# Graph layer and routed feed-forward on one core: the last five tiles of both network stages as three and two, constants and tail products at another place

**Trace summary.** How to read it: one execution, slowest core, us unless ns; L and a number is a source line. 1 busy time by engine, 2 the same in 40 slices (tenths; PEclk the granted TensorE clock), 3 DMA queues, 4 the chain that set the end, 5 groups by cost and what they waited for, 6 DMA issues and landing times.

```text
span 1209.7 us, 15753 instructions
## 1 busy us (share of the span) xinstructions
PE 1033.7 (85%) x4561; PEld 769.1 (64%) x4561; DVE 1011.3 (84%) x2405; ACT 485.1 (40%) x1439; POOL 464.5 (38%) x344
## 2 busy tenths in 40 slices
PE   3287799999978384379999999999999986899996
PEld 1154456656545362157888888888888872588885
DVE  6899999999999999858898888988888557575672
ACT  3556577778842152022332233332233323233430
POOL 0088830888200002376466444565441000223411
PEclk9698899999996787589999999999999966699997
DMA  9899999999988999433344433343331130111100
GB/s 314 307 318 370 343 353 363 354 367 365 337 320 325 407 414 343 188 98 103 97 153 130 130 123 102 125 152 123 127 111 46 46 100 13 37 36 48 53 26 20
DMA packets 96013, 235.53 MB, mean 195 GB/s; under 512 B 13703, under 2 KB 68764, under 8 KB 89682
## 3 DMA queue, kind: packets, MB, share of 16 engines
q1 hardware_dynamic: 49890, 156.61, 34.9%
q10 hardware_dynamic: 31248, 44.71, 10.3%
q0 software_dynamic: 14816, 33.53, 10.1%
HBM read 154.25 MB, written 80.55 MB: 194 GB/s over the span
## 4 chain that ended last, share of the span: by engine, by line
PE 53%; DVE 4%; issue 1%; ACT 0%; DMA 0%; POOL 0%; DVEq 0%; POOLq 0%
PE psR L67 5%; PE psQ L56 5%; PE psQ L57 5%; PE psQ L58 5%; PE psKx L56 5%; PE psKx L57 5%; PE psKx L58 5%; PE psC L67 5%; PE psR L68 3%; PE psC L68 2%; PE psT L2012 1%; PE psQ L2033 1%; PE psKx L2033 1%; PE psR L66 1%; PE psC L66 1%
## 5 line engine op out<-in xcount | busy, mean ns | idle before, releaser
L459 POOL DMA_INDIRECT graw<-in_edge_attr,ic x98 | 143.2, 1461 | 74.9 <-DVE ob L949 39.4
L946 DVE SCALAR_TENSOR_TENSOR ob<-ob,mQ,mx 128x96 f32<-128x96 f32 x392 | 122.3, 312 | 4.4
L949 DVE SCALAR_TENSOR_TENSOR ob<-ob,kQ,xb 128x96 f32<-128x96 f32 x392 | 122.0, 311 | 0.1
L636 POOL DMA_INDIRECT near<-ends_d,blki x49 | 87.8, 1791 | 72.9 <-DVEq L854 58.3
L636 POOL DMA_INDIRECT near<-in_dst,rowi x49 | 87.8, 1793 | 59.7 <-DVEq L863 45.1
L1688 ACT ACTIVATE hT_hi<-psQ 128x512 fp32r<-128x512 f32 (+1 forms) x52 | 29.8, 574 | 185.6 <-PE psQ L2033 185.6
L1829 PE MATMUL psQ<-Wqk,xT 128*128 128x512 f32 (+1 forms) x196 | 96.6, 617 | 0.0
L934 DVE TENSOR_TENSOR xb<-xb 128x1536 f32<-128x1536 f32 x49 | 86.1, 1758 | 1.7
L932 DVE TENSOR_TENSOR mx<-xb 128x1536 f32<-128x1536 f32 x49 | 85.6, 1747 | 1.1
L1688 ACT ACTIVATE hT_hi<-psKx 128x512 fp32r<-128x512 f32 (+1 forms) x52 | 29.8, 574 | 96.1 <-PE psKx L2033 96.1
L67 PE MATMUL psR<-W2w,hT_hi 128*128 128x512 f32 (+1 forms) x175 | 66.3, 414 | 1.7 <-DVE x L1101 1.7
(11 more groups left out here) (499 smaller groups left out, 3270.0 us busy)
## 6 DMA issues: line engine op xcount, KB each, us to landing
xb<-in_edge_attr SPq DMA_DIRECT2D x49, 1536.0 KB, 10.6
scan_d<-ob SPq DMA_DIRECT2D x49, 768.0 KB, 6.3
yrow_d<-yr SPq DMA_DIRECT2D x48, 132.0 KB
xg<-in_x ACTq DMA_DIRECT2D x12, 512.0 KB, 10.3
xT_d<-xT ACTq DMA_DIRECT2D x12, 512.0 KB, 7.2
base_d<-dcur ACTq DMA_DIRECT2D x12, 512.0 KB
qT_d<-qT ACTq DMA_DIRECT2D x12, 512.0 KB, 8.8
out_x<-xres SPq DMA_DIRECT2D x48, 128.0 KB
```

The lines of the kernel that those rows point to most:

```text
L459: nc.gpsimd.indirect_dma_start(out=to.rearrange("p i f -> p (i f)"), out_offset=None, in_=raw_v, in_offset=bass.IndirectOffsetOnAxis(ap=ic ...
L636: nc.gpsimd.indirect_dma_start(out=near[:, t, :], out_offset=None, in_=table, in_offset=bass.IndirectOffsetOnAxis(ap=rows[:, t:t + 1], axi ...
L946: nc.vector.scalar_tensor_tensor(o[:, q, 0:EF], prev[:, 0:EF], mQ[:, bass.ds(c * TQ + q, 1)], mx[:, q, 0, :], ALU.min, ALU.max).then_inc(s ...
L949: nc.vector.scalar_tensor_tensor(o[:, q, EF:AGG], prev[:, EF:AGG], kQ[:, bass.ds(c * TQ + q, 1)], X[:, q, 0, :], ALU.mult, ALU.add).then_i ...
```

**Old kernel.**

| | before |
|---|---|
| median of three runs | 1208.15 us (1207.38 to 1210.46) |
| profiled execution, its own time | 1211.47 us |
| its span | 1209.7 us |
| PE busy (of the span) | 1033.7 us (85%) |
| DVE busy | 1011.3 us (84%) |
| ACT busy, POOL busy | 485.1 us, 464.5 us |

**Computes.**

```python
xn = layernorm(x)
# graph part: per node sum, maximum and mean of its edges' features
out1 = segment_sum(edge_attr, dst); cnt = segment_sum(1, dst)
out2 = where(cnt > 0, segment_max(edge_attr, dst), 0)
out3 = out1 / maximum(cnt, 1)
h = concat([xn, out1, out2, out3, u[0]])            # 256 + 3*96 + 64
gnn = relu(h @ W1 + b1) @ W2 + b2 + xn              # hidden width 1024
# attention part: q, k, v of 256; k2 and q2 are normalised squares of the centred k and q
mix = (v + q2 @ (k2.T @ v) / sqrt(N)) @ W_out + b_out
x = x + gnn + mix
# feed-forward for 3124 chosen rows only
y = layernorm(x); w = y @ wr + br
sel = indices of the 3124 largest w
z = (gelu(y[sel] @ w1 + b1) @ w2 + b2) * w[sel]
x = x + y;  x[sel] += z
```

**Modification.**

1. First network: its last five tiles go as one round of three tiles (384 columns) and one of two (256 columns, of which the second tile's last 22 columns hold no node) in place of four and one. The loads, gathers, semaphore counts and the parity of PSUM banks follow.
2. Last network: its last five tiles likewise go as three and two.
3. The four products of W1's tail rows (`tail_part`) and ScalarE's copies of them move from after the scan's last transposes to right after the last attention group.
4. VectorE's constants of the selection (22 lines of small operations) move from between the last two rounds of the first network to the passage, ahead of parts 3 and 4 of the first aggregate; GpSimd's operations that feed them move from behind its work for the first network to the passage, between the scatter of the repaired rows and the wait for it.

```diff
+            def part_of(g):
+                return (2, P) if isinstance(g, int) and g == GROUPS else (3, P) if isinstance(g, int) and g == GROUPS - 1 else (GT, P)
+            def begin(g):
+                return TILES - 2 if isinstance(g, int) and g == GROUPS else g * GT
+            def odd(g, t):
+                return (t + (TILES - 2 if isinstance(g, int) and g == GROUPS else 0)) % 2
             def chosen(g):
-                return (1, SLAST) if g == SGROUPS else (GT, P)
+                return (2, P) if g == SGROUPS else (3, P) if g == SGROUPS - 1 else (GT, P)
+            def place(g):
+                return STILES - 2 if g == SGROUPS else g * GT
+            def rows_at(k):
+                return SLAST if k == STILES - 1 else P
...
@@ gpsimd, the passage
                                              in_=fix[:, :], in_offset=None).then_inc(s_fixs, 16)
+                pool.wait_ge(s_t2, TILES)
+                pool.wait_ge(s_fs, TILES)
+                nc.gpsimd.iota(numi[:, :], pattern=[[1, DIG]], base=1, channel_multiplier=0).then_inc(s_iota, 1)
+                nc.gpsimd.iota(ri[:, :], pattern=[[1, LB]], base=0, channel_multiplier=0).then_inc(s_iota, 1)
+                nc.gpsimd.memset(tri[:, :], 1.0).then_inc(s_iota, 1)
+                pool.wait_ge(s_iota, 3)
+                nc.gpsimd.affine_select(out=tri[:, :], in_=tri[:, :], compare_op=ALU.is_gt, fill=0.0, base=0,
+                                        pattern=[[1, P]], channel_multiplier=-1).then_inc(s_iota, 1)
                 pool.wait_ge(s_fixs, 16)
                 gather_scan(0, GT, P, s_g0s)
...
@@ vector, the first network
                     nc.vector.memset(yr[:, :, NF:YROW], 0.0).then_inc(s_u, 1)
                     dve.wait_ge(s_u, 1)
+                    selection_constants()
                     for part in range(3, 5):
                         aggregate(0, 0, 0, part)
...
                     for g in range(10, 12):
                         turn(g, g % 2, g // 2)
-                    selection_constants()
                     turn(GROUPS, 0, GROUPS // 2)
                     deviation(GROUPS)
-                    finish(GROUPS, 0)
+                    for t in range(2):
+                        finish(GROUPS, t)
...
@@ scalar, the passage
                 attention_rows(GROUPS, 0, GROUPS // 4 * 16)
+                weights(GROUPS)
                 for e in range(4):
                     act.wait_ge(s_t2o[e], 16 * (GROUPS // 4 + (e == 0)))
...
-                weights(GROUPS)
...
@@ tensor, the passage
                 attention(GROUPS, 0, GROUPS // 4 * 16 + 16)
+                for i in range(4):
+                    tail_part(i)
                 pe.wait_ge(s_max, CHUNKS * TQ + 1)
                 pe.wait_ge(s_sum, CHUNKS * TQ + 1)
...
-                for i in range(4):
-                    tail_part(i)
```

More of the change, by code:

```diff
@@ L567, in load @@
                     def load(g, e):
-                        nt, rows = shape(g)
+                        nt, rows = part_of(g)
                         n = nt * rows
+                        if isinstance(g, int) and g == GROUPS:
+                            for t, (o, lo, n) in enumerate(((GROUPS - 1, (GT - 1) * P, P), (GROUPS, 0, LAST))):
+                                r0 = (begin(g) + t) * P
+                                sp.dma_start(xTr[e][:, :, t * P:t * P + n], xT_d[o:o + 1, :, :, lo:lo + n].rearrange("o p c n -> p (o c) n")).then_inc(s_ld[e], 16)
+                                sp.dma_start(bg[e][0:n, t, :], base_d[r0:r0 + n, :]).then_inc(s_lb[e], 16)
+                                sp.dma_start(tg[e][0:n, t, :], att_d[r0:r0 + n, :]).then_inc(s_lb[e], 16)
+                            return
                         sp.dma_start(xTr[e][:, :, 0:n], xT_d[bass.ds(g, 1), :, :, 0:n].rearrange("o p c n -> p (o c) n")).then_inc(s_ld[e], 16)
@@ L576, in store @@
                     def store(g):
-                        nt, rows = shape(g)
+                        nt, _ = part_of(g)
                         for t in range(nt):
-                            r0 = bass.ds(g * GT * P + t * P, rows)
-                            sp.wait_ge(s_res, g * GT + t + 1)
+                            rows = LAST if isinstance(g, int) and g == GROUPS and t == 1 else P
+                            r0 = bass.ds(begin(g) * P + t * P, rows)
+                            sp.wait_ge(s_res, begin(g) + t + 1)
                             sp.dma_start(out[r0, :], xres[0:rows, t, :]).then_inc(s_st, 16)
-                            sp.wait_ge(s_fin, g * (GT * NFIN) + t * NFIN + NFIN)
+                            sp.wait_ge(s_fin, begin(g) * NFIN + t * NFIN + NFIN)
                             sp.dma_start(yrow_d[r0, :], yr[0:rows, t, :]).then_inc(s_st, 16)
                     def turn(g, e):
-                        nt, rows = shape(g)
+                        nt, rows = part_of(g)
                         if not isinstance(g, int) or g >= 1:
@@ L700, in node_stage @@
                     add_attention(2, 0, 64)
-                    with pool.Fori(2, 6) as h:
+                    with pool.Fori(2, 5) as h:
                         gather(h * 2, 0)
@@ L705, in node_stage @@
                         add_attention(h * 2, 0, h * 32 + 32)
+                    gather(10, 0)
+                    add_attention(9, 1, 5 * 32)
+                    gather(11, 1)
+                    add_attention(10, 0, 6 * 32)
                     gather(GROUPS, 0)
                     add_attention(GROUPS - 1, 1, 6 * 32)
-                    add_attention(GROUPS, 0, 7 * 32)
+                    add_attention(GROUPS, 0, 6 * 32 + 64)
                 node_stage()
[L711 to L717, removed]
                 def last_network():
@@ L725, in scatter @@
                     def scatter(g):
-                        nt, rows = chosen(g)
-                        for t in range(nt):
+                        for t in range(chosen(g)[0]):
+                            k = place(g) + t
+                            rows = rows_at(k)
                             pool.wait_ge(s_z, written(g, t))
                             nc.gpsimd.indirect_dma_start(
-                                out=out, out_offset=bass.IndirectOffsetOnAxis(ap=lst[0:rows, g * GT + t:g * GT + t + 1], axis=0),
+                                out=out, out_offset=bass.IndirectOffsetOnAxis(ap=lst[0:rows, k:k + 1], axis=0),
                                 in_=zo[0:rows, t, :], in_offset=None).then_inc(s_out, 16)
@@ L1016, in aggregate @@
                     def aggregate(g, e, h, part):
-                        nt, rows = shape(g)
+                        nt, rows = part_of(g)
                         r, ts = slice(0, rows), slice(0, nt)
-                        cols = bass.ds(g * GT, nt)
+                        cols = bass.ds(begin(g), nt)
                         am0, as0 = g * NAM, g * NAS
@@ L1094, in add_up @@
                     def add_up(g, e, t):
-                        nt, rows = shape(g)
-                        k = g * GT + t
+                        nt, rows = part_of(g)
+                        k = begin(g) + t
                         dve.wait_ge(s_o, k + 1)
-                        nc.vector.tensor_tensor(x2[0:rows, t, :], bg[e][0:rows, t, :], psO[t % 2][0:rows, NF:2 * NF], ALU.add).then_inc(s_x2, 1)
+                        nc.vector.tensor_tensor(x2[0:rows, t, :], bg[e][0:rows, t, :], psO[odd(g, t)][0:rows, NF:2 * NF], ALU.add).then_inc(s_x2, 1)
                         dve.wait_ge(s_x2, k * 2 + 1)
-                        nc.vector.tensor_tensor(x2[0:rows, t, :], x2[0:rows, t, :], psO[t % 2][0:rows, 0:NF], ALU.add).then_inc(s_x2, 1)
+                        nc.vector.tensor_tensor(x2[0:rows, t, :], x2[0:rows, t, :], psO[odd(g, t)][0:rows, 0:NF], ALU.add).then_inc(s_x2, 1)
                         dve.wait_ge(s_x2, k * 2 + 2)
@@ L1105, in variances @@
                     def variances(g):
-                        nt, rows = shape(g)
-                        dve.wait_ge(s_ln2, g * GT + nt)
+                        nt, rows = part_of(g)
+                        dve.wait_ge(s_ln2, begin(g) + nt)
                         r, n = slice(0, rows), slice(0, nt)
@@ L1144, in finish @@
                     def finish(g, t):
-                        nt, rows = shape(g)
+                        nt, rows = part_of(g)
                         r = slice(0, rows)
-                        k0 = g * (GT * NFIN) + t * NFIN
-                        dve.wait_ge(s_y, g * GT + t + 1)
+                        k0 = begin(g) * NFIN + t * NFIN
+                        dve.wait_ge(s_y, begin(g) + t + 1)
                         nc.vector.scalar_tensor_tensor(prod[r, :], yr[r, t, 0:NF], 1.0, wrb[r, 0:NF], ALU.mult, ALU.mult,
@@ L1180, in turn @@
                                 deviation(g - 1)
-                            if m >= GT and (not isinstance(g, int) or g >= 1):
+                            if m >= GT and (not isinstance(g, int) or g >= 1) and m - GT < part_of(g - 1)[0]:
```

(30 more changed lines are left out.)

64 lines of the change are left out of this document (32 added, 32 removed).

**Outcome.** The edit saved 1.6% of the run time.

The changed kernel took 1191.35 us (median of four runs, 1188.73 to 1194.52) against 1209.31 for the kernel before (a fourth run of it, 1212.91, came with these): a ratio of 0.9841, 95% interval 0.9803 to 0.988, or 18 us less. The forecast was 1187, range 1180 to 1195. The profiled execution took 1192.08 us, with a span of 1190.3, 19.4 less than before.

What follows compares the result with a forecast made beforehand. The prediction took TensorE to bound both networks, never resting in full rounds. Gains of 13.5 us (first network), 5 (last network) and 2.5 (passage) sum to 21 us, so 1187 us, range 1180 to 1195.

Steps and rivals of the forecast that it cites:

- First network: Its last five tiles as three and two: 14.5 us less, about 1 given back before the selection, net 13.5.
- Last network: Its last five tiles as three and two: 7.0 us less, about 2 given back, net 5.
- Why the old last round was slow: First network's single tile: short products do not fill TensorE, it waits 0.99 us for VectorE's constants, granted clock 0.59.
- a later expectation: Before testing parts 3 and 4 alone: single tile's short products lower the clock without VectorE's stall; time about 1208 us.
- Passage: Scan to first network: VectorE's 7.10 us wait goes, node products start some 7 us earlier, transposes about 3; gain 2.5.
- The slower case: Constants fully delay scan's reads and first aggregate, VectorE holds up wider last rounds: about 1213 us; chance of slower 0.03.

Runs made afterwards that it cites:

- The moves alone: Kernel before with only parts 3 and 4 of the change (tail products and constants moved), rounds of four and one tile kept: 1203.38 us, ratio 0.992.

**Why the prediction was right, and where it was not.**

**The main cause was forecast.** The last five tiles of both networks as three and two are the gain. With these rounds alone, and the constants and tail products at their old places, the kernel took 0.9838 of the time before (0.9812 to 0.9865); the whole change took 0.9841 (0.9803 to 0.988).

**First network: right.** The forecast was that five tiles would cost 5/4 of a full round, 44.6 us in place of 59.2, and that the second tile in the last round would lengthen the way to the selection by 1 us. From the last output product of the eleventh round, the last that both kernels share, to the read of the last tile's result it went from 59.4 to 45.7 us, 13.7 less, and the way from there to the selection from 5.3 to 6.4. TensorE had no wait in the two rounds and the full clock, as forecast.

**Last network: right.** Forecast 5 us: 7 from the narrower rounds, less 2 given back by the second tile. The two traces give 5.5, of which 6.7 from the rounds and 1.2 given back, and with the last network alone put back to four and one its end took 3.9 us longer.

**Why the old last round was slow: partly wrong.** I counted the short products and the stall behind the constants as one cause, and held in a later expectation that short products alone bring the clock down. The moves alone show otherwise: with the constants elsewhere and no stall, the 104 products of 106 columns ran at the full clock, 11.6 us in place of about 18, and the kernel took 0.992 of the time before (0.9893 to 0.9948). So of the 12.6 us that the first network gained up to the selection, 8.8 could be had without new rounds, by taking the constants and their stall away; and with rounds of 256 columns the stall, 0.77 us in the trace, costs 1.0 us and no clock. Neither short products alone nor a wait alone was enough there; the kernel before had both. How much of the wait it took is not shown: the clock fell 0.2 us after the wait of 0.99 us had begun, and one trace shows it. The moves are worth nothing on top of the rounds because the rounds alone had already saved the clock and the passage gave nothing; the two gains do not add.

**Passage: wrong, by 3 us.** The step that failed is "TensorE's node products start some 7 us earlier, the transposes behind them about 3. Gain 2.5". Counted from the scan's end the node products started 7.0 us earlier and the transposes 3.5, as forecast, and yet the first round ended 0.6 us later. An earlier start does not move a fixed point: GpSimd's two sums stand at the end of a queue of 28 gathers and start 52.7 us after the scan's end in the kernel before, 53.3 in the changed one, and in all seven traces that have one or both sums there, the VectorE operation with two inputs in SBUF that ran beside them ended only behind them. In both it was the subtraction that makes the low part of the next round's node features, 1.23 us alone: in the kernel before it began at 556.0 us and took 4.87, in the changed one at 554.5 and took 5.95. With the first sum moved ahead of twelve of these gathers, the subtraction took 1.23 us and the first round ended 3.3 us earlier, 2.7 less than in the kernel before, where 2.5 had been forecast; the kernel took 1189.33 us, 0.9814 of the time before (0.9788 to 0.984). That is where the forecast's missing 3 us lay: 18 measured against 21.

**The slower case** (1213 us, if the constants delayed the scan's reads and the first aggregate and VectorE held up the wider last rounds) did not come: the constants fitted into the wait for the scan's reads, which still ended 1.61 us behind them, and TensorE had no wait in the last rounds. Its first half comes without the tail products' move: with the constants alone moved, the passage took 7.2 us longer, the last network's end 1.6 us longer because the clock fell earlier among its products of 52 columns and stayed at half to the last product, and the two ate the 8.8 us won at the first network's last round: the time was 0.9983 of before (0.996 to 1.0006).

What stays open: why the whole spread of the kernel with the constants alone is as wide as 12 us. Only one of its executions was seen in a trace, with a mean granted clock of 0.904; its two fastest, 1201.89 and 1203.32 us, had 0.914 and 0.917. That points to the clock without showing where it fell in them.

**What to carry to other kernels.**

A last round much narrower than the others should be priced by the trace, not by its columns: spread the rest over the last two rounds, and before crediting the width, see what else sits in that round, since the constants that stalled it for 1 us cost nine here. When work is moved out of a wait, follow the chain to the next thing that does not move with it, such as a slow engine's queue, before counting the gain. And test parts of a change in all combinations where they act on the same round: here 1.6% and 0.8% together gave 1.6%.

**What was not expected of the hardware.**

**GpSimd's sums hold VectorE.** A GpSimd sum of two SBUF tiles takes 2.4 us, and a VectorE operation with two SBUF inputs that meets it takes about its own time plus what is left of the sum. The kernel before shows it in a later round, VectorE and then GpSimd (0.41 us is the usual time of the first):

```profile
587.40 0.41 DVE L1150 SCALAR_TENSOR_TENSOR prod<-yr,wrb 128x256 f32<-128x256 f32 x1
...
588.58 2.44 DVE L1150 SCALAR_TENSOR_TENSOR prod<-yr,wrb 128x256 f32<-128x256 f32 x1
```

```profile
588.32 2.41 POOL L694 TENSOR_TENSOR bg<-bg,tg 128x1024 f32<-128x1024 f32 x1
```

The Trainium skill, "SBUF — State Buffer", section "Who interferes with whom", says that a VectorE instruction with two SBUF inputs contends with a GpSimd instruction that reads SBUF, and that the one that comes second is blocked until the first is done. By that rule the held operation would last until just behind the sum, and the traces agree: 588.58 + 2.44 is 0.29 us behind the sum's end. Which of two comes second the recorded starts do not settle: with the tail products and constants alone moved, the held subtraction is recorded from 553.66, 0.51 us before the sums (554.17), and yet it ends 1.1 us behind them. VectorE operations that read PSUM beside a sum kept their usual length (with GpSimd's first sum moved ahead of its gathers, the next sum ran from 559.39 to 561.81, and VectorE's subtraction from PSUM at 559.90 took 0.41 us).

It goes the other way too: in the kernel before, an issue of a gather by GpSimd, 0.95 us otherwise, takes 2.76 where a select of VectorE with two SBUF inputs, of 2.55 us, runs, and ends 0.82 us behind it.

```profile
540.60 2.55 DVE L1036 TENSOR_TENSOR graw<-graw,kSel 128x2304 f32<-128x2304 f32 x1
```

```profile
541.21 2.76 POOL L459 DMA_INDIRECT graw<-in_edge_attr,ic  x1 [0.30 <-issue]
```

**The clock of a busy TensorE can halve.** It stood at the full 2.4 GHz through 11.6 us of products of 106 columns back to back. With a wait of 0.99 us in the middle of such products it fell to half, 0.2 us into the wait, and the products behind the wait ran 11.3 us at 0.50 without bringing it back, although the trace shows the engine busy. Among products of 52 columns it fell from 1.00 to 0.51 without any wait. Products of 256 columns held the full clock with a wait of 0.77 us among them. Products of 512 and 256 columns held it behind a wait of 2.80 us, and lost it for some 3 us about a microsecond after waits of 3.18 and 3.27 us.
